# A transformer block on 8 cores: AV products five tiles behind the scores, six buffers of squared scores, and small tiles moved to make room

## The edit

AV is emitted five units behind the scores instead of three, and `a_ph` has six buffers instead of four; the square stays two units behind. Two buffers more are 4096 bytes more of each partition. To make room, `a_lo2`, which holds low-rank factors, is halved to 2048 columns: the other half of each factor now lies 64 partitions further down, `afc` is loaded twice, `apj` in two halves, and the scaling of the other factors takes six steps instead of five. The three bias rows move from `a_lo1` to `g_b3`, on partitions of the broadcast tile `a_bc` that this does not use.

```diff
-        a_ph = at("a_ph", 4 * 1024, BF16, R3 + 8192)
-        a_nd = at("a_nd", 2 * 1024, F32, R3 + 16384)
-        a_bc = at("a_bc", 1024, F32, R3 + 24576)
-        a_lo2 = at("a_lo2", 4096, BF16, R3 + 28672)
+        a_ph = at("a_ph", 6 * 1024, BF16, R3 + 8192)
+        a_nd = at("a_nd", 2 * 1024, F32, R3 + 20480)
+        a_bc = at("a_bc", 1024, F32, R3 + 28672)
+        a_lo2 = at("a_lo2", 2048, BF16, R3 + 32768)
...
+        g_b3 = at("g_b3", 1024, BF16, R3 + 28672)
...
-            k_lo.append(P.dma("gpsimd", msem("afc"), lambda E: E.dma_start(
-                out=a_lo1[0:16, :], in_=d_afc)))
-            k_lo.append(P.dma("gpsimd", msem("apj"), lambda E: E.dma_start(
-                out=a_lo2[32:48, :], in_=d_apj)))
+            for h in range(2):
+                k_lo.append(P.dma("gpsimd", msem(f"afc{h}"), lambda E, h=h: E.dma_start(
+                    out=a_lo1[64 * h:64 * h + 16, :], in_=d_afc)))
+                k_lo.append(P.dma("gpsimd", msem(f"apj{h}"), lambda E, h=h: E.dma_start(
+                    out=a_lo2[64 * h + 32:64 * h + 48, :], in_=d_apj[:, h * 2048:(h + 1) * 2048])))
...
-            t = cast(a_lo1[64:67, :], b, [t])
-            t = cast(a_lo1[64:66, :], g_bm16[64:66, :], [t])
-            t = cast(a_lo1[64:65, :], g_b16[64:65, :], [t])
+            t = cast(g_b3[64:67, :], b, [t])
+            t = cast(g_b3[64:66, :], g_bm16[64:66, :], [t])
+            t = cast(g_b3[64:65, :], g_b16[64:65, :], [t])
...
-            w_src.append((d_bfcT[:, i * 1024:(i + 1) * 1024], 0, 16))
-        w_src.append((d_bpjT, 32, 16))
+            w_src.append((d_bfcT[:, i * 1024:(i + 1) * 1024], 64 * (i // 2), 16))
+        for h in range(2):
+            w_src.append((d_bpjT, 64 * h + 32, 16))
...
             if wt == 0:
                 cc = (i % 4) * 2 + hf
-                lt, rt = a_lo1[0:16, cc * 128:(cc + 1) * 128], a_lo2[0:16, (i // 4) * 512:(i // 4 + 1) * 512]
+                p0 = 64 * (i // 16)
+                lt, rt = a_lo1[p0:p0 + 16, cc * 128:(cc + 1) * 128], a_lo2[p0:p0 + 16, (i // 4 % 4) * 512:(i // 4 % 4 + 1) * 512]
             else:
                 f = i - 32
-                lt, rt = a_lo2[32:48, f * 128:(f + 1) * 128], a_lo1[32:48, hf * 512:(hf + 1) * 512]
+                p0, c0 = 64 * (f // 16) + 32, (f % 16) * 128
+                lt, rt = a_lo2[p0:p0 + 16, c0:c0 + 128], a_lo1[p0:p0 + 16, hf * 512:(hf + 1) * 512]
...
-        ph_av = [None] * 4
+        ph_av = [None] * 6
...
-            q = u % 4
+            q = u % 6
...
-                    spread += [ch_do(("lora", i), lambda i=i: do_lora(i)) for i in range(5)]
+                    spread += [ch_do(("lora", i), lambda i=i: do_lora(i)) for i in range(6)]
...
-        for u in range(NU + 3):
+        for u in range(NU + 5):
...
-            if u >= 3:
-                emit_av(u - 3)
+            if u >= 5:
+                emit_av(u - 5)
```

More of the change, by code:

```diff
@@ L482, in do_lora @@
             if i < 4:
-                dst, p0, c = a_lo2[0:16, i * 1024:(i + 1) * 1024], 0, 2
-            else:
-                dst, p0, c = a_lo1[32:48, :], 32, 3
+                p0, c = 64 * (i // 2), 2
+                dst = a_lo2[p0:p0 + 16, (i % 2) * 1024:(i % 2 + 1) * 1024]
+            else:
+                p0, c = 64 * (i - 4) + 32, 3
+                dst = a_lo1[p0:p0 + 16, :]
             t = P.op("vector", lambda E: E.tensor_scalar(
@@ L501, in quant_round @@
                 return
-            k = 69 + i
+            k = 70 + i
             o = w_take(k)
@@ L511, in merge_half @@
             i, hf = divmod(m, 2)
-            wt, sl, o = i // 32, i % 2, ((69 + i) % 3) * 1024
+            wt, sl, o = i // 32, i % 2, ((70 + i) % 3) * 1024
             if m == 0:
@@ L519, in merge_half @@
                 cc = (i % 4) * 2 + hf
-                lt, rt = a_lo1[0:16, cc * 128:(cc + 1) * 128], a_lo2[0:16, (i // 4) * 512:(i // 4 + 1) * 512]
+                p0 = 64 * (i // 16)
+                lt, rt = a_lo1[p0:p0 + 16, cc * 128:(cc + 1) * 128], a_lo2[p0:p0 + 16, (i // 4 % 4) * 512:(i // 4 % 4 + 1) * 512]
             else:
                 f = i - 32
-                lt, rt = a_lo2[32:48, f * 128:(f + 1) * 128], a_lo1[32:48, hf * 512:(hf + 1) * 512]
+                p0, c0 = 64 * (f // 16) + 32, (f % 16) * 128
+                lt, rt = a_lo2[p0:p0 + 16, c0:c0 + 128], a_lo1[p0:p0 + 16, hf * 512:(hf + 1) * 512]
             tp = P.op("tensor", lambda E: E.matmul(ps, lt, rt, start=True, stop=True),
-                      waits=[lo_tok[0], k_lo[0], k_lo[1], free])
+                      waits=[lo_tok[0], free] + k_lo)
             z = a_w[:, o + hf * 512:o + (hf + 1) * 512]
@@ L531, in merge_half @@
             if hf == 1:
-                w_free[(69 + i) % 3] = tb
+                w_free[(70 + i) % 3] = tb
                 dst = d_wfcb[i // 4, :, (i % 4) * 1024:(i % 4 + 1) * 1024] if wt == 0 else d_wpb[i - 32, :, :]
@@ L643, in gen @@
                     P.op("tensor", lambda E, ps=ps, oh=oh: E.matmul(
-                        ps, g_one[64:67, :], a_lo1[64:67, oh * 512:(oh + 1) * 512],
+                        ps, g_one[64:67, :], g_b3[64:67, oh * 512:(oh + 1) * 512],
                         start=True, stop=False), waits=[k_bo[0], k_one, free], sig=False)
@@ L730, in emit_square @@
             s, pr, j, i, last, pieces = seq_units[u]
-            n, q = u_cols(u), u % 4
+            n, q = u_cols(u), u % 6
             ph = a_ph[:, q * 1024:(q + 1) * 1024].rearrange("p (h n) -> p h n", h=2)
@@ L943, in build_program @@
                 cols_left -= u_cols(u)
-            if u >= 3:
-                emit_av(u - 3)
+            if u >= 5:
+                emit_av(u - 5)
         assert mg["done"] == 128 and all(c.key[0] == "proj" for c in chains)
         for fb in range(4, FB):
-            load_wfc(fb, [ph_av[(NU - 1) % 4]])
+            load_wfc(fb, [ph_av[(NU - 1) % 6]])
         fc_free = [s_read[0], s_read[0], s_read[1], s_read[1]]
```

## The computation

```python
def _L0_attn_ref(x, w_qkv, w_proj, b_proj):          # x: 16 x 2048 x 1024, 16 heads of 64
    qkv = jnp.einsum('btc,fc->btf', x, w_qkv)
    ...
    scores = jnp.einsum('bhqd,bhkd->bhqk', q, k) * hs ** (-0.5)
    p = jax.nn.softplus(scores)
    p = p * p
    causal = jnp.tril(jnp.ones((t, t), dtype=p.dtype))
    p = p * causal
    attn = p / (jnp.sum(p, axis=-1, keepdims=True) + 1e-09)
    out = jnp.einsum('bhqk,bhkd->bhqd', attn, v)
    ...
    return jnp.einsum('btc,oc->bto', out, w_proj) + b_proj

def fake_quant_weight(w, bits=8):
    qmax = 2.0 ** (bits - 1) - 1
    scale = jnp.max(jnp.abs(w)) / qmax
    wq = jnp.clip(jnp.round(w / scale), -qmax - 1, qmax) * scale
    ...

def qat_lora_linear(x, W, b, A, B):                  # rank 16
    base = jnp.einsum('bsi,oi->bso', x, fake_quant_weight(W)) + b
    lora = jnp.einsum('bsr,or->bso', jnp.einsum('bsi,ri->bsr', x, A), B)
    return base + 2.0 * lora

x = _layernorm(x + _L0_attn_ref(x, ...))
h = jax.nn.gelu(qat_lora_linear(x, W_fc, ...), approximate=False)   # 1024 -> 4096
x = _layernorm(x + qat_lora_linear(h, W_proj, ...))                 # 4096 -> 1024
```

## Where the time went without the edit

| what | value |
|---|---|
| time, median of 3 | 2100.75 us |
| profiled execution, its time | 2098.54 us |
| its span, first to last instruction | 2097.0 us |
| TensorE matmul busy | 1918.7 us (91%) |
| VectorE busy | 1003.3 us (48%) |
| ScalarE busy | 853.7 us (41%) |
| GpSimd busy | 372.6 us (18%) |
| mean granted clock of the core shown | 0.972 |
| last AV product starts | 1184.5 us |

### Its profile

How to read it: one execution, slowest core, us unless ns; L and a number is a source line. 1 busy time by engine, 2 the same in 40 slices (tenths; PEclk the granted TensorE clock), 3 DMA queues, 4 the chain that set the end, 5 groups by cost and what they waited for, 6 DMA issues and landing times.

```text
span 2097.0 us, 26757 instructions; the slowest of 8 cores (2086.1 to 2097.0 us)
## 1 busy us (share of the span) xinstructions
PE 1918.7 (91%) x8724; PEld 761.2 (36%) x8898; DVE 1003.3 (48%) x1621; ACT 853.7 (41%) x1026; POOL 372.6 (18%) x483
## 2 busy tenths in 40 slices
PE   6897996897899999999868899999999999999998
PEld 2332332232333333322223344444444444444443
DVE  2586887875778677788757522020111111010202
ACT  2474665774433566677634420403131222213130
POOL 1121212221134221122212121010111101010201
PEclk9998998998999999999979999999999999999999
DMA  8556555456488544344396572020202020110101
GB/s 143 131 144 132 147 153 143 110 121 141 120 216 223 132 107 121 98 131 128 125 242 175 177 236 91 0 91 10 86 15 71 30 71 31 52 59 21 60 11 50
DMA packets 117886, 227.86 MB, mean 109 GB/s; under 512 B 59269, under 2 KB 59525, under 8 KB 115048
## 3 DMA queue, kind: packets, MB, share of 16 engines
q1 hardware_dynamic: 108904, 194.51, 30.9%
q0 software_dynamic: 8848, 31.63, 9.1%
HBM read 181.70 MB, written 58.98 MB: 115 GB/s over the span
## 4 chain that ended last, share of the span: by engine, by line
PE 76%; DMA 8%; DVE 8%; issue 5%; ACT 1%; POOL 1%; SPq 0%; DVEq 0%; POOLq 0%; ACTq 0%
PE ps_s L962 21%; PE ps_f L1014 10%; PE ps_a L1014 10%; PE ps_f L368 9%; PE ps_a L751 8%; PE ps_s L707 6%; PE ps_f L649 5%; PE ps_f L392 4%; DVE a_ph L733 2%; DMA a_bc<-recscr 2%; DVE a_QO L812 2%; PE ps_f L524 2%; DMA g_den<-a_nd 1%; DMA a_w<-wpF 1%; ACT a_ph L718 1%
## 5 line engine op out<-in xcount | busy, mean ns | idle before, releaser
L718 ACT ACTIVATE a_ph<-ps_s 128x1024 bf16<-128x1024 f32 (+1 forms) x576 | 559.8, 976 | 463.3 <-PE ps_s L707 461.2
L969 ACT ACTIVATE b_h<-ps_s,g_bfc,g_scl 128x512 bf16<-128x512 f32 x256 | 198.8, 777 | 645.6 <-PE ps_s L962 645.6
L962 PE MATMUL ps_s<-b_xT,b_Wfc 128*128 128x512 bf16 x2006 | 442.2, 379 | 2.2
L751 PE MATMUL ps_a<-a_ph,a_V 128*65 128x512 bf16 (+3 forms) x1280 | 347.6, 360 | 81.9 <-DVE a_ph L733 53.1
L733 DVE TENSOR_TENSOR a_ph<-a_ph 128x1024 bf16<-128x1024 bf16 (+1 forms) x576 | 380.7, 685 | 31.9 <-ACT a_ph L718 19.1
L368 PE MATMUL ps_f<-a_xT,a_wqk 128*128 128x512 bf16 x974 | 294.8, 396 | 37.5 <-DMA a_xT<-xT 17.5
L1019 DVE SCALAR_TENSOR_TENSOR g_x<-ps_a,g_scl,g_x 128x512 f32<-128x512 f32 x32 | 24.0, 751 | 569.1 <-PE ps_a L1014 569.1
L962 PEld LDWEIGHTS ps_s<-b_xT,b_Wfc 128*128 128x128 bf16 x2048 | 200.7, 98 | 242.5 <-issue 1.5
L725 POOL TENSOR_TENSOR a_ph<-a_ph,g_mask 128x256 bf16<-128x256 bf16 x256 | 200.6, 801 | 483.7 <-ACT a_ph L718 482.8
L707 PE MATMUL ps_s<-a_QO,a_K 64*128 64x512 bf16 (+3 forms) x1280 | 223.4, 362 | 2.7 <-ACT a_QO L378 2.5
L1014 PE MATMUL ps_a<-b_Wp,b_h 128*128 128x512 bf16 x1004 | 223.1, 379 | 1.2 <-ACT b_h L969 0.2
(11 more groups left out here) (57 smaller groups left out, 917.7 us busy)
## 6 DMA issues: line engine op xcount, KB each, us to landing
a_w<-wfc SPq DMA_DIRECT2D x64, 512.0 KB, 5.6
a_w<-wpF SPq DMA_DIRECT2D x64, 512.0 KB, 4.7
a_bc<-recscr SPq DMA_DIRECT2D x64, 256.0 KB, 4.6
g_x<-x SPq DMA_DIRECT2D x32, 512.0 KB, 4.3
x1scr<-g_x SPq DMA_DIRECT2D x32, 512.0 KB, 5.1
g_x<-x1scr SPq DMA_DIRECT2D x32, 512.0 KB, 3.2
out<-g_x SPq DMA_DIRECT2D x32, 512.0 KB, 2.6
a_wqk<-wqk POOLq DMA_DIRECT2D x16, 512.0 KB, 7.6
```

The costliest lines, as they stand in the source:

```text
L718: s_read[sl] = P.op("scalar", lambda E: E.activation(dst, src, AF.Softplus, scale=HS ** -0.5), waits=[tok, ph_av[q]])
L751: tok = P.op("tensor", lambda E, c0=c0, n=n, off=off, x0=x0, hd=hd, fin=fin: E.matmul(ps_a[0:65, hd * 512 + c0: hd * 512 + c0 + n], V4[:, ...
L962: tok = P.op("tensor", lambda E, cc=cc, c0=c0: E.matmul(ps, b_Wfc[:, c0:c0 + 128], b_xT[:, (g % 2) * 4096 + cc * 512:(g % 2) * 4096 + (cc ...
L969: h_tok[(g, f)] = P.op("scalar", lambda E: E.activation(b_h[:, f * 512:(f + 1) * 512], ps, AF.Gelu, bias=g_bfc[:, f:f + 1], scale=g_scl[:, ...
```

## Forecast, written ahead of the run

TensorE was taken to set the pace of the attention passes, stopped by late squares from a VectorE near its own limit. 2100.75 - 27 (squares) - 3 (clock) + 4 (later normalisation) gave about 2075 us, range 2044 to 2103.

## Measured

The edit hardly moved the run time (-0.39%).

The kernel after takes 2094.0 us (median of 19 runs) where the kernel before takes 2102.46 us on the same chips: ratio 0.9961, 95% interval 0.9952 to 0.997. That is 8.5 us less, a third of the 25.75 us that were forecast. Some executions of either kernel take longer (2133 to 2371 us here) with a lower granted clock on one die; they are left out of every ratio, and out of the times given for the experiments.

A forecast was written before the change was run, and what follows sets the result against it.

The forecast's parts named there:

- the stalls: Attention passes: TensorE's 28 waits for squares, 53.1 us in all; half taken as gained by AV's deeper lag, 27 us.
- the output projection: Its 16.2 us wait on TensorE was to stay; 4 us back were charged for the normalisation coming two tiles later.
- the clock: Attention stretches with granted clock 0.92 to 0.93: fewer stalls should keep it up, 3 us more gained.
- What bounds the stage: Attention passes, up to about 1190 us: TensorE sets the pace, stopping in program order when AV's squares are not ready.
- the wait for the accumulator: TensorE waiting for the AV accumulator not yet copied out, 20.8 us, was to stay as it was.
- the next PSUM bank that VectorE must free: Attention passes: place where a VectorE stall can come back despite more slack; given no size of its own.
- The normalisation two tiles later: Normalisation behind AV in the attention passes comes two tiles later: 4 us back.
- The room that was made: Low-rank factors: one more load and one more scaling, under 1 us each, off the path; bias rows cost nothing.
- The way to the other side: Rival: VectorE short of time, nothing gained, later normalisation delays output projections at sequence ends; about 2107 us, no separate chance.

## Afterwards

### Why the forecast was right in kind and three times too large

The forecast was 2075 us with a range of 2044 to 2103; measured were 2094.0 us, against 2102.46 before. The direction, the range and the likeliest class (within 2%) are right. The gain, 8.5 us for some 26, is not. Set side by side (an estimate, since waits do not turn into time one for one): the stalls gave 18 us for the forecast's 27, the output projection took 10 for 4, and the clock gave nothing for 3.

**What bounds the stage.** The forecast had TensorE stopping in program order because VectorE, itself stopped by DMAs, was late with the squares, and five tiles of lag covering most of that. That is right. TensorE's wait for squares fell from 48.5 to 11.8 us, mean of eight cores.

**The main cause of the small gain: the stall moved to the accumulator copy.** The forecast took half of the 53.1 us as gained and let the wait for the accumulator, 20.8 us, stay as it was. That is the step that failed. The stalls of VectorE did not go away: it waited 53.9 us for denominators and weight loads before and 67.2 us after, in the mean of eight cores. What changed is what TensorE meets first: the second half of the accumulator is copied out by VectorE, and this copy is emitted one tile before the next group needs the accumulator, at any lag. A stall of 5.33 and 1.49 us on weight loads, with the maxima that waited for them, now shows as a wait of 10.08 us for that copy. The wait rose from 22.4 to 41.4 us in the mean of eight cores, so of 36.7 us gained at the squares 19.0 came back at once. Nearly all of this happened in the first 320 us, where squares fell from 19.8 to 2.3 us, the accumulator wait rose from 8.1 to 26.6 us, and all waits together hardly changed (54.2 and 53.3 us); there VectorE's waits for weight loads also grew, from 14.1 to 35.6 us. With the new layout at the old lag they were 13.4 us, so the growth goes with the deeper lag; why, no run tells. With the copy done by ScalarE, which waits for no DMA here, the kernel of lag five took 0.9775 of the kernel before (after: 0.9961), 39 us less, though VectorE waited as long for weight loads (41.9 us in all for 40.9). With the same copy on ScalarE and the lag of three it was 0.99, 21 us less than before; the 18 us between (8 to 28 by the intervals) are the gain of the lag, with its layout, that the copy on VectorE had kept. The forecast had said that a stall can come back at "the next PSUM bank that VectorE must free", but it priced that as a discount on the squares and left the row of that very bank unchanged.

**The normalisation two tiles later.** The forecast gave it 4 us. Two runs that each undo a part of it won 8 us (3 to 13 by the intervals) and 7.6 us (1 to 14); no run had both, so a cost of about 16 us is an estimate.
- In SyncE's queue the broadcast and the fetch of a normalisation fell behind a transposing load whose issue held the queue for 17.54 us. The output projection's wait grew from 16.2 to 26.6 us. With the two transposes moved two tiles later too, it was 20.0 us and the ratio 0.9923, 8 us less, though the normalisation was as late: here most of the cost was the place in the queue, not the lateness.
- In the second sequence the scaling came to stand right before the eviction of a V bank, for which a merge then waited 2.0 to 2.3 us, three times on one core. From 600 to 830 us the waits grew by less than 6 us, but the granted clock fell from 0.99 to 1.00 down to 0.95 to 0.96 on every core. With the normalisation of three head pairs two tiles sooner the clock was 0.98 to 1.00 and the kernel 7.6 us faster. That the order and not the lateness did it is argued, as that run changed both.

**The clock.** The forecast gave 3 us back for fewer stalls. The mean granted clock is 0.971 before and after: the time given up to the lower clock (one less the granted clock, times the length of the stretch) fell from 33.6 to 24.8 us in the first 600 us and rose from 1.1 to 10.5 us in the stretch from 600 to 830 us. In that stretch of the kernel after, the eight cores waited 38 times for 2.0 to 2.7 us, for a PSUM bank that VectorE had yet to free; at 36 of these the clock fell from 2.4 to 1.2 GHz, during the wait or within 1.5 us behind it. The kernel before had no wait that long there, and 5 falls of the clock on eight cores where the kernel after had 38. The Trainium skill, "TensorE: Matmul & The Clock Gate", section "A second HAM failure mode: psum-queue depth-cycling", says that short idles between groups of matmuls that cycle through PSUM banks, if frequent enough, make the clock swing. The trace agrees in part: the clock swings and the waits are for banks, but nearly every fall stands at a single wait of 2.0 to 2.7 us, of which a core had no more than five in 230 us.

**The room that was made.** The forecast called the folded factors and moved bias rows free. With the layout alone and the lag of three the kernel was 0.35% slower (1.0017 to 1.0053), 7 us. The deeper lag alone is thus worth 15.6 us, and nearly half of that paid for its buffers. The loss arises at 310 to 380 us, where VectorE waits 13.2 us for weight loads instead of 9.4. That the sixth scaling step does this, by crowding the maxima of that window, is argued, not shown.

**The way to the other side.** It was that VectorE has no time to spare, so that nothing is gained, and that the later normalisation holds up the output projections, for 2107 us. The first half did not come true, as 8.5 us were gained with VectorE doing the same work; but its load counts, since the copies taken off it brought 21 us even at the old lag. Its second half, that the later normalisation holds up output projections, did: their wait rose from 16.2 to 26.6 us. The forecast had this only in the rival and kept the 16.2 us in its sum.

### What to carry to other kernels

When an in-order engine stalls, list all that it owes to the bottleneck engine and how far ahead each is emitted; more buffers on one of these can move much of the wait to the one with the least slack (here 19.0 of 36.7 us), so price that row as growing, and give the thing with no slack to an engine that does not stall. A deeper lag also shifts everything chained behind it: compare the order of the queues before and after, the DMA queue too, above all around an issue that holds its queue long. And measure the layout change that makes the room by itself.

### What the runs showed of the hardware

- One transposing load held SyncE's queue for 17.54 us on issue and the next one 5.51 us, two together for 10.10 us in another run and 19.11 us in the kernel before; the plain DMAs shown beside them took 0.46 to 0.54 us. Small DMAs on a critical chain belong ahead of it.
- Five waits of TensorE of 2.0 to 2.7 us in 230 us of otherwise dense matmuls went with a granted clock of 0.95 in place of 0.99 (core 4). Over 230 us that is 9 us, more than the 6 us or so by which the waits had grown. With these waits gone, and one of 3.1 to 3.6 us on seven of the eight cores in their place, the clock was 0.98 to 1.00 again, though all waits of the stretch were still 12.5 us (13.5 with them). Not every such wait cost clock: of the 38 on eight cores, two went with no fall.
